# Causal attention scores and row maxima as half-array products, with a new order of the products on TensorE

## The edit

A score is now two products: one of 64 rows (`sa`: parts 00, 10, 01, 11) that starts the sum, and one of 34 rows (`sb`: parts 20, 02 and the two rows of the maximum) that ends it. The even heads have the 64 rows on partitions 0 to 63 and the 34 rows from partition 64; the odd heads have them the other way round. The products for the maxima use the 64 rows alone, and their triangle is added by two products of 64 rows in place of one of 128. Even and odd heads alternate, so consecutive products of the list lie on opposite halves of the array. The maxima are listed one at a time, spread before, between and behind the score products, with the step's first score products issued in the step before. The maxima of two heads are negated, turned, split and stored together. A group's operands are loaded by 20 transfers in place of 9, of the same bytes in all. The number of reductions and of exponentials, and their shapes, stay.

```diff
+LOADS = [(z, 64 * odd + row, odd, k, n) for odd in (0, 1)
+         for z, row, k, n in ((0, 0, 0, 2), (0, 32, 0, 2), (1, 0, 0, 1), (1, 16, 0, 1), (1, 32, 1, 1), (1, 48, 1, 1))]
+LOADS += [(z, 64 - 64 * odd + row, odd, k, 1) for odd in (0, 1) for z, row, k in ((0, 0, 2), (0, 16, 0), (1, 0, 0), (1, 16, 2))]
+NL = len(LOADS)
+
+
...
 def max_items(g):
-    for j in range(4):
+    for p in (0, 1):
         for t in range(16):
             for kc in range(t // 4 + 1):
-                yield ("max", g, j, t, kc)
-        yield ("neg", g, j)
-        yield ("nturn", g, j)
+                for j in (2 * p, 2 * p + 1):
+                    yield ("max", g, j, t, kc)
 
 
...
+    def maximum(item):
+        unit(*item)
+        g, j, t, kc = item[1:]
+        if (j % 2, t, kc) == (1, 15, 3):
+            o("neg", g, j // 2)
+            turns.append([3, ("nturn", g, j // 2)])
+        else:
+            for x in list(turns):
+                x[0] -= 1
+                if x[0] == 0:
+                    turns.remove(x)
+                    unit(*x[1])
+
+    turns = []
 
...
     part0 = chain(route(0), scatter(0))
     proj = [project(b) for b in range(4)]
-    for part in range(9):
+    for part in range(NL):
         o("loadg", 1, part)
-    for g in range(16):
-        pumps = []
-        if g % 4 == 0 and g > 0:
-            pumps.append([proj[g // 4 - 1], 0.0, 4])
-        if g % 4 == 3:
-            pumps.append([proj[g // 4], -8.0, 2])
-        if g >= 8:
-            pumps.append([part0, 0.0, 0.7 if g == 12 else 1.7 if g > 12 else 1.4])
-        mu = list(max_items(g + 1)) if g < 15 else []
-        done = 0
-        first = 11 if g == 0 else 0
-        for i in range(40):
-            want = min(len(mu), -(-len(mu) * max(0, i + 1 - first) // (38 - first)))
-
-            def one():
-                nonlocal done
-                if done < want:
-                    unit(*mu[done])
-                    done += 1
-
-            o("st", g, i, 0)
-            one()
-            o("st", g, i, 1)
-            o("exp", g, i, 0)
-            one()
-            if len(pend) == 2:
-                values(*pend.pop(0))
-            one()
-            o("st", g, i, 2)
-            one()
-            o("st", g, i, 3)
-            o("exp", g, i, 1)
-            while done < want:
-                one()
-            pend.append((g, i))
-            if i >= 2:
-                pumped(pumps)
-            tick()
-            part = (i - 12 if g == 0 else i - 4)
-            if g < 14 and 0 <= part < 27 and part % 3 == 0:
-                o("loadg", g + 2, part // 3)
-            if i == 8 and g < 15:
-                o("loadv", g + 1)
-            if g == 15 and 9 <= i < 27 and i % 3 == 0:
-                o("w13", (i - 9) // 3)
-        if g % 4 == 0 and g > 0:
+    mu = [item for g in range(1, 16) for item in max_items(g)]
+    done = 0
+
+    def maxima(upto):
+        nonlocal done
+        while done < upto:
+            maximum(mu[done])
+            done += 1
+
+    def flat_turns():
+        while turns:
+            unit(*turns.pop(0)[1])
+
+    order = [(g, i) for g in range(16) for i in range(40)]
+    o("sa", 0, 0, 0)
+    o("sa", 0, 0, 1)
+    o("sb", 0, 0, 0)
+    o("sb", 0, 0, 1)
+    o("exp", 0, 0, 0)
+    pumps = []
+    for n, (g, i) in enumerate(order):
+        if i == 0:
+            pumps = []
+            if g % 4 == 0 and g > 0:
+                pumps.append([proj[g // 4 - 1], 0.0, 4])
+            if g % 4 == 3:
+                pumps.append([proj[g // 4], -8.0, 2])
+            if g >= 8:
+                pumps.append([part0, 0.0, 0.7 if g == 12 else 1.7 if g > 12 else 1.4])
+        want = min(len(mu), max(160 * max(0, n - 10) // 26, 0) if n < 37 else 160 + 4 * (n - 36))
+        quota = (want - done) // 2 * 2
+        at = done
+        ahead = order[n + 1] if n + 1 < len(order) else None
+        if len(pend) == 2:
+            values(*pend.pop(0))
+        maxima(at + (quota + 2) // 4)
+        o("sa", g, i, 3)
+        o("sa", g, i, 2)
+        maxima(at + quota // 2)
+        if ahead:
+            o("sa", *ahead, 0)
+            o("sa", *ahead, 1)
+        o("sb", g, i, 3)
+        o("sb", g, i, 2)
+        o("exp", g, i, 1)
+        maxima(at + quota // 2 + (quota + 2) // 4)
+        if ahead:
+            o("sb", *ahead, 0)
+            o("sb", *ahead, 1)
+        maxima(at + quota)
+        if ahead:
+            o("exp", *ahead, 0)
+        if i == 38:
+            flat_turns()
+        pend.append((g, i))
+        if i >= 2:
+            pumped(pumps)
+        tick()
+        part = (i - 12 if g == 0 else i - 4)
+        if g < 14 and 0 <= part < NL:
+            o("loadg", g + 2, part)
+        if i == 8 and g < 15:
+            o("loadv", g + 1)
+        if g == 15 and 9 <= i < 27 and i % 3 == 0:
+            o("w13", (i - 9) // 3)
+        if i == 39 and g % 4 == 0 and g > 0:
             drain(proj[g // 4 - 1])
...
-        identb = A("identb", [128, 128], BF16)
-        m1 = A("m1", [128, 128], BF16)
+        pick = A("pick", [128, 2, 128], BF16)
+        tri = A("tri", [128, 2, 128], BF16)
...
-                    dst, z, row, k, n = ((QO, 0, 0, 0, 3), (QO, 0, 48, 0, 2), (QO, 0, 80, 0, 1), (KO, 1, 0, 0, 1), (KO, 1, 16, 0, 1),
-                                         (KO, 1, 32, 0, 1), (KO, 1, 48, 1, 1), (KO, 1, 64, 1, 1), (KO, 1, 80, 2, 1))[part]
-                    sync.dma_start(dst[row:row + 16 * n, k3],
-                                   parts_d[b, h0:h0 + 4, z, k:k + n].rearrange("h k d t -> (k d) h t")).then_inc(s[f"l_g{k3}"], 16)
+                    z, row, odd, k, n = LOADS[part]
+                    sync.dma_start((QO, KO)[z][row:row + 16 * n, k3, odd:4:2, :],
+                                   parts_d[b, h0 + odd:h0 + 4:2, z, k:k + n].rearrange("h k d t -> (k d) h t")
+                                   ).then_inc(s[f"l_g{k3}"], 16)
...
                 elif name == "max":
                     g, j, t, kc = at
                     k3, n = (g + 2) % 3, min(512, 128 * (t + 1) - 512 * kc)
                     bank = u.bank[item]
-                    q.wait_ge(s[f"l_g{k3}"], 144 * (g // 3 + 1))
+                    q.wait_ge(s[f"l_g{k3}"], 16 * NL * (g // 3 + 1))
                     if item in freed:
                         q.wait_ge(*freed[item])
-                    mm = pe.matmul(PB[:, bank, 0:n], QO[0:96, k3, j, 128 * t:128 * t + 128], KO[0:96, k3, j, 512 * kc:512 * kc + n],
+                    half = slice(64 * (j % 2), 64 * (j % 2) + 64)
+                    mm = pe.matmul(PB[:, bank, 0:n], QO[half, k3, j, 128 * t:128 * t + 128], KO[half, k3, j, 512 * kc:512 * kc + n],
                                    start=True, stop=True)
                     if kc == t // 4:
-                        mm = pe.matmul(PB[:, bank, n - 128:n], identb[:, :], m1[:, :], start=False, stop=True, skip_group_check=True)
+                        pe.matmul(PB[:, bank, n - 128:n], pick[half, 0, :], tri[half, 0, :], start=False, stop=True, skip_group_check=True)
+                        mm = pe.matmul(PB[:, bank, n - 64:n], pick[half, 1, :], tri[half, 1, 64:128], start=False, stop=True,
+                                       skip_group_check=True)
                     mm.then_inc(s["max"], 1)
                 elif name == "nturn":
-                    g, j = at
-                    q.wait_ge(s["nm"], o.n("neg", g, j))
+                    g, p = at
+                    q.wait_ge(s["nm"], o.n("neg", g, p))
                     q.wait_ge(*freed[item])
-                    pe.transpose(PB[0:16, u.bank[item], 0:128], nm[:, j, :], ident[:, :]).then_inc(s["nturn"], 1)
-                elif name == "st":
+                    pe.transpose(PB[0:32, u.bank[item], 0:128], nm[:, 2 * p:2 * p + 2, :].rearrange("q j t -> q (j t)"),
+                                 ident[:, :]).then_inc(s["nturn"], 1)
+                elif name == "sa":
                     g, i, j = at
                     c, kt = STEPS[i]
                     k3, p = (g + 2) % 3, j // 2
                     n, c0 = nb(i)
                     q0 = 512 * c + c0
-                    q.wait_ge(s[f"l_g{k3}"], 144 * (g // 3 + 1))
-                    q.wait_ge(s[f"w_nm{j}"], 32 * (g + 1))
-                    if g:
-                        q.wait_ge(s["l_ones"], 32)
+                    rows = slice(64 * (j % 2), 64 * (j % 2) + 64)
+                    q.wait_ge(s[f"l_g{k3}"], 16 * NL * (g // 3 + 1))
                     if o.n("exp", g, i, p) > 2:
                         q.wait_ge(s["exp"], o.n("exp", g, i, p) - 2)
-                    mm = pe.matmul(PB[:, j, 0:n], KO[0:98, k3, j, 128 * kt:128 * kt + 128], QO[0:98, k3, j, q0:q0 + n],
-                                   start=True, stop=True)
-                    if j % 2:
-                        mm.then_inc(s["st"], 1)
+                    pe.matmul(PB[:, j, 0:n], KO[rows, k3, j, 128 * kt:128 * kt + 128], QO[rows, k3, j, q0:q0 + n],
+                              start=True, stop=False).then_inc(s["sa"], 1)
```

(93 more changed lines are left out.)

2 lines of the change are left out of this document (removed).

## The computation

```python
h = layernorm(x) * (1 + ca) + sa
q, k, v = split(h @ qkv_w + qkv_b)            # [4, 16 heads, 2048, 16]
q, k = rotary(q), rotary(k)
scores = where(causal, q @ k.T * hd ** -0.5, -inf)
attn = softmax(scores)
x = x + ga * ((attn @ v) @ out_w + out_b)
h = layernorm(x) * (1 + cb) + sb
x = x + gb * (routed_experts(h) + shared_expert(h))
```

## The kernel as it stood

| | us |
|---|---|
| median of 3 runs | 3320.68 (3320.06 to 3322.53) |
| profiled execution, its own time | 3327.59 |
| its span | 3325.8 |
| TensorE busy | 3052.6 (92%) |
| VectorE busy | 2285.5 (69%) |
| ScalarE busy | 1602.8 (48%) |
| GpSimd busy | 1314.5 (40%) |
| L934 products for the maxima, 2560 | 896.6 |
| L956 score products, 2560 | 819.9 |
| L975 value products, 5120 records | 601.2 |
| L1338 reductions on VectorE, 2560 | 1406.3 |

### Profiler output for the unedited kernel

The page is one execution under the profiler, slowest core; times in us unless marked ns, Lnnn a source line. Parts: engine busy times, 40 slices in busy tenths (PEclk is TensorE's granted clock), DMA queues, the critical chain, the costliest instruction groups (busy, mean ns, idle before and its releaser), DMA issues.

```text
span 3325.8 us, 50278 instructions
## 1 busy us (share of the span) xinstructions
PE 3052.6 (92%) x17108; PEld 1493.8 (45%) x17108; DVE 2285.5 (69%) x4981; ACT 1602.8 (48%) x2593; POOL 1314.5 (40%) x1684
## 2 busy tenths in 40 slices
PE   7777599999999999999999999998899989999998
PEld 4433133334433334333333433334666666666666
DVE  7888388887788887799997778832473224444487
ACT  3322456665566665466555466674233333333333
POOL 6756111224522124421125647634205654333275
PEclk9989799999999999899999999999999999999999
DMA  5832623222311321321323335324226655554486
GB/s 167 203 111 86 122 36 54 50 55 55 90 38 33 56 63 50 81 43 27 56 54 104 105 84 142 95 95 135 86 89 209 205 184 149 145 149 142 130 237 199
DMA packets 279623, 350.21 MB, mean 105 GB/s; under 512 B 58488, under 2 KB 236296, under 8 KB 279112
## 3 DMA queue, kind: packets, MB, share of 16 engines
q1 hardware_dynamic: 248492, 271.79, 31.5%
q0 software_dynamic: 30208, 71.87, 7.4%
q10 hardware_dynamic: 672, 3.34, 0.4%
HBM read 206.51 MB, written 139.21 MB: 104 GB/s over the span
## 4 chain that ended last, share of the span: by engine, by line
PE 68%; DVE 17%; POOL 5%; issue 4%; DMA 4%; ACT 2%; SPq 1%; ACTq 0%; DVEq 0%; POOLq 0%
PE PB L934 13%; PE PB L975 13%; PE PB L1037 12%; PE PB L956 10%; DVE mx L1338 10%; PE PB L1064 8%; PE PB L987 3%; POOL yg L1688 3%; PE PB L1050 2%; PE PB L1026 2%; PE PB L905 1%; PE PB L937 1%; DMA KO<-qk_parts 1%; DMA yg<-y_slots,sidu 1%; DVE xn L1291 1%
## 5 line engine op out<-in xcount | busy, mean ns | idle before, releaser
L1338 DVE TENSOR_REDUCE mx<-PB 128x1 f32<-128x512 f32 (+3 forms) x2560 | 1406.3, 602 | 252.2 <-PE PB L937 149.8
L1508 ACT ACTIVATE P<-PB 128x1024 f32<-128x1024 f32 (+3 forms) x1280 | 1100.7, 895 | 771.8 <-PE PB L956 768.7
L934 PE MATMUL PB<-KO,QO 96*128 96x512 bf16 (+3 forms) x2560 | 896.6, 355 | 86.4 <-DVE mx L1338 52.8
L956 PE MATMUL PB<-QO,KO 98*128 98x512 bf16 (+3 forms) x2560 | 819.9, 352 | 15.1 <-DVE PB L1363 11.6
L975 PE MATMUL PB<-P,V 128*17 128x512 f32 (+3 forms) x5120 | 601.2, 542 | 17.3 <-POOL P L1625 16.8
L934 PEld LDWEIGHTS PB<-KO,QO 96*128 96x128 bf16 x2560 | 250.1, 98 | 756.3 <-DVE mx L1338 505.3
L1037 PE MATMUL PB<-W,xT 128*128 (+1 forms) x1400 | 522.8, 497 | 21.1 <-issue 20.6
L1625 POOL TENSOR_SCALAR_AFFINE_SELECT P<-P 128x256 f32<-128x256 f32 x512 | 207.3, 414 | 563.1 <-ACT P L1508 558.5
L1430 DVE TENSOR_TENSOR ha<-sl,PB 128x192 f32<-128x192 f32 x350 | 123.7, 354 | 437.4 <-ACT sl L1553 436.3
L1688 POOL DMA_INDIRECT yg<-y_slots,sidu x256 | 245.4, 959 | 333.4 <-DVE acc L1422 175.4
L1064 PE MATMUL PB<-W,haT 96*128 (+1 forms) x1400 | 366.1, 384 | 10.5 <-DVE yo L1440 5.2
(11 more groups left out here) (162 smaller groups left out, 2836.8 us busy)
## 6 DMA issues: line engine op xcount, KB each, us to landing
xq<-x_slots SPq DMA_DIRECT2D x286, 128.0 KB, 2.5
qk_parts<-pt SPq DMA_DIRECT2D x192, 128.0 KB, 2.4
KO<-qk_parts SPq DMA_DIRECT2D x96, 256.0 KB, 5.1
y_slots<-yo SPq DMA_DIRECT2D x191, 128.0 KB
rden<-rden_rows SPq DMA_DIRECT2D x256, 64.0 KB, 2.0
QO<-qk_parts SPq DMA_DIRECT2D x16, 768.0 KB, 7.8
y_slots<-mx SPq DMA_DIRECT2D x95, 128.0 KB
v_rows<-vst SPq DMA_DIRECT2D x16, 544.0 KB, 3.4
```

Source lines behind the costliest of these rows:

```text
L934: mm = pe.matmul(PB[:, bank, 0:n], QO[0:96, k3, j, 128 * t:128 * t + 128], KO[0:96, k3, j, 512 * kc:512 * kc + n], start=True, stop=True)
L956: mm = pe.matmul(PB[:, j, 0:n], KO[0:98, k3, j, 128 * kt:128 * kt + 128], QO[0:98, k3, j, q0:q0 + n], start=True, stop=True)
L1338: dve.tensor_reduce(mx[:, j, t, kc:kc + 1], PB[:, u.bank[item], 0:n], AX.X, ALU.max).then_inc(s["mx"], 1)
L1508: act.activation(P[:, pbuf(g, i, p), :, 0:n], PB[:, 2 * p:2 * p + 2, 0:n], ACT.Exp, scale=0.25).then_inc(s["exp"], 1)
```

## Forecast, written ahead of the run

TensorE was taken to bound attention: 195 us off for maxima and 20 back leave 1425 of 1600 us, 1450 with waits. With 150 us off there and 10 in attention outside it, 3160 us was predicted, range 3080 to 3270.

## Measured

The kernel now needs 1.6% less time.

The changed kernel takes 3269.05 us (median of 4 runs, 3262.33 to 3275.64) against 3320.86 us before: ratio 0.9841, interval 0.9828 to 0.9853, or 52 us less. The time fell, by about a third of the 160 us forecast. The first exponential starts at 344.9 us of the span (347.0 before) and the last at 2233.0 (2285.5 before), so most of the gain lies in attention; between the two it takes 1888 us in place of 1938.5. Attention therefore reaches from 347 to 2286 us in the kernel before, and not from about 420 to 2200 us: the last of its 16 groups (2192 to 2286 us) lies wholly behind the stretches of the earlier trace rows.

What follows compares the result with a forecast made beforehand.

Steps and rivals of the forecast that it cites:

- 1425 us of TensorE alone: Attention stretch of 1600 us: TensorE's own need after 195 us off for maxima and 20 us back for the triangle.
- 1450 with waits: Same 1600 us stretch: expected length, as TensorE and VectorE are nearly level with three banks between them; 150 us off.
- Overlap of the halves: Attention scores on TensorE: opposite halves run together, eight half products in the time of four; taken as likely.
- TensorE's own time: TensorE in attention: maxima at half the array fall from 390 us by 195, triangle adds 20, leaving about 1425 us.
- ScalarE gets closer but does not set the pace: Attention: ScalarE, busy 242 of 400 us before, comes nearer to the limit without becoming it.
- VectorE as the second wall: Attention: VectorE keeps 1325 us of 1600, less some 20 for maxima turned in pairs, nearly level with TensorE.
- The other side: Attention: halves do not overlap, four extra score products a step cost 490 us, maxima save nothing, 3810 us; no chance given.

## Review

### Why the prediction had the direction right and the size wrong

The forecast was 3160 us (160 less); measured were 3269 (52 less).

**Main cause.** The new list alone needs no more of TensorE than forecast, but waits for ScalarE and VectorE took most of the gain back. The forecast summed 1600 us of attention (500 to 2100 us of the span) and expected 1425 us of TensorE alone and 1450 with waits. A group of attention that carries nothing else took 106.8 us before; scaled to it, the forecast comes to 95 us for TensorE alone and 97 us with waits. Measured, the new list alone takes 89.6 us (with the exponentials and the reductions both halved), and the kernel took 101.0. With only the exponentials halved the group took 95.6 us, with only the reductions halved 98.6. So the waits cost 11.4 us a group where the forecast had about 2, and neither engine explains them alone: lifting ScalarE gives 5.4, lifting VectorE 2.4, both 11.4. The same exponentials that filled the 1600 us before took 1539 us after the change and 1363 with both halvings, against 1450 forecast: 89 of the 108 missing us are there.

**Overlap of the halves: right.** Two 64-row products of 512 columns start within 0.01 us of each other and the next pair 0.23 us later, as one whole product did before. The score work, eight halves for four wholes, stayed level. The Trainium skill, TensorEngine Tiling (Array Packing), under Key Properties, says that different tiles can load weights and multiply in parallel. The trace agrees, with 0.23 us for a pair of halves.

**TensorE's own time: no longer than forecast.** 195 us off for the maxima and 20 back for the triangle were forecast in about 1600 us, or 11%. The plain group shows 16% (106.8 to 89.6), but that holds also the waits that the list of before had; how much of it is work saved was not measured.

**"ScalarE gets closer but does not set the pace": this step failed.** It was read from ScalarE's busy share, 242 of 400 us. What counts is a loop in TensorE's order. A score is now an opening and a closing product. The next step's opening products stand ahead of this step's closing products, and wait there for this step's first exponential; the second exponential waits for the closing products. So a full step costs two exponentials, 1.94 us, and a turn of TensorE, 0.73 us: 2.67 us, again and again, with four maxima in the step, with reductions half as long, and with no maxima at all. With the exponentials and the reductions halved, the median full step is 2.40 us. The last group shows it best, where VectorE is busy 12 us of 111. Before the change, its ScalarE ran exponentials back to back; after it, two and a wait. Timeline of ScalarE in that group, before and then after (L1508 and L1570 are the exponentials, L1515 a copy of finished values):

```profile
2213.24 3.03 ACT L1508 ACTIVATE P<-PB 128x1024 f32<-128x1024 f32 x3
2216.16 0.60 ACT L1515 ACTIVATE osb<-PB 128x512 f32<-128x512 f32 x1
2216.64 3.79 ACT L1508 ACTIVATE P<-PB 128x1024 f32<-128x1024 f32 x4
```

```profile
2156.40 1.94 ACT L1570 ACTIVATE P<-PB 128x1024 f32<-128x1024 f32 x2 [0.24 <-PE PB L1015]
2159.07 1.94 ACT L1570 ACTIVATE P<-PB 128x1024 f32<-128x1024 f32 x2 [0.73 <-PE PB L1015]
2161.74 1.94 ACT L1570 ACTIVATE P<-PB 128x1024 f32<-128x1024 f32 x2 [0.73 <-PE PB L1015]
```

That group has no maxima, hence nothing to win from the change, and grew from 93.3 to 110.5 us: 17 us of the missing ones in one place. The forecast did not look at it: it lies behind the 1600 us that were summed. With halved exponentials it came to 98.7, so 12 of the 17 us hang on ScalarE. The rest is in part the group's first step, 4.51 us against 2.01 before: TensorE waits 1.7 us for the store of the last maxima, and its granted clock then falls from 1.00 to 0.50 for some 7 us, where the kernel before had 1.00 throughout (stretch, length, TensorE, weight loads, VectorE, ScalarE, GpSimd, clock, DMA):

```profile
2124.00:2126.00 2.00, 0.45 (x4) 0.14 (x4) 0.00 (x0) 0.00 (x0) 0.63 (x2) 0.94 0.04 7
2126.00:2128.00 2.00, 1.56 (x15) 0.39 (x14) 0.00 (x0) 1.97 (x3) 0.58 (x2) 0.50 0.00 0
```

**VectorE as the second wall: seen, and set too low outside the plain groups.** The forecast took one share (1325 of 1600 us, less 20) for all of attention, and so left VectorE some 145 us of slack in its 1450. Where extra work sits on VectorE there is none: in the two groups that carry the routing and no projection it is busy 96 to 97% of the time (93 to 94% before), and the chain of waits there has its reductions at 44.9%, against 5.1% in a plain stretch. Halving the reductions took 46.5 us from the four groups that carry the routing, 18 us from the first group and some 16 us from the stage before attention, against 2.4 us from a plain group. These places hold much of the gain that did not come; from those four groups the change took 21 us of 515.

**The other side.** The forecast named halves that do not overlap, with 3810 us. That did not happen. When the products for the maxima were put back on 96 rows, between pairs of halves, the kernel took 3647.8 us, 327 us more than before the change: the new order without half arrays for the maxima brings nothing. Each change between halves and the whole array costs 0.10 us there, so the run does not price the half arrays by themselves.

**What stays open.** How much of the 2.67 us loop is due to the order of the list and how much to a score being two products. Moving the closing products ahead removed the wait for ScalarE (15.2 us in a plain group) and brought a wait of closing for opening products (15.4 us); the kernel took 3285.1 us, of which some 4 us come from a stretch of the last group at half clock. An order free of both waits was not tried. Nor were the exponentials and reductions halved in the kernel before, so how much of the step from 106.8 to 89.6 us is work that TensorE no longer has, and how much are waits that the old list had too, is not shown.

### What to carry to other kernels

When the bound engine is relieved, another engine's busy share does not tell whether it will be the next limit (here ScalarE, busy 69% of a plain group). Follow the loops that the in-order list makes with the others (here: exponential, opening product, closing product, exponential) and add up one turn. Look separately at the stages that the change does nothing for, as a new order can cost there what it gains elsewhere. Halving one engine's work shows little where two limits lie close together (here 5.4 and 2.4 us a group, and 11.4 for both); halve each and both.

### What the runs showed of the hardware that was not expected

- A change of how the array is divided costs 0.10 us: 0.32 to 0.33 us from a 512-column product of one kind to the next of another, 0.22 us within a kind. With six of them more in a full step, and the maxima on 96 rows, the step went from 2.67 to 3.46 us. The Trainium skill, TensorEngine Tiling (Array Packing), Key Properties, says that changing the tiling mode drains TensorE. The trace agrees in that each change costs time, 0.10 us.
- A product that adds to the bank of another on the opposite half, and waits for it by semaphore, starts 0.45 us after it (512 columns), twice the 0.22 us at which products follow each other.
- A wait of 1.7 us for a store, at the start of a group, was followed by a fall of the granted clock from 1.00 to 0.50 for some 7 us. With the closing products moved ahead, the low clock lasted from about 2128 to 2151 us of the span; four full steps took 14.4 us there in place of 10.7.
